# Moving the scaling half of each layer normalisation behind the next piece of VectorE work

**Profiler page.** How to read it: one execution, slowest core, us unless ns; L and a number is a source line. 1 busy time by engine, 2 the same in 40 slices (tenths; PEclk the granted TensorE clock), 3 DMA queues, 4 the chain that set the end, 5 groups by cost and what they waited for, 6 DMA issues and landing times. The chain is left out here.

```text
span 933.4 us, 16405 instructions
## 1 busy us (share of the span) xinstructions
PE 752.8 (81%) x5660; PEld 505.1 (54%) x5660; DVE 593.9 (64%) x1394; ACT 409.2 (44%) x840; POOL 173.4 (19%) x212
## 2 busy tenths in 40 slices
PE   3567768887888887788998999997587876788997
PEld 2334444464677777643554444444354553677896
DVE  4656654276665364858689879675767645753454
ACT  1123343304353447754675565552144434643453
POOL 4100100121303121051221011111411004003113
PEclk9779997998997899987999999997789885787998
DMA  9600000060212430020000000000023101013433
GB/s 298 221 1 2 1 2 2 1 252 1 68 54 91 125 105 19 18 59 6 3 4 5 4 6 5 6 4 1 1 108 109 55 2 46 18 58 113 131 102 103
DMA packets 37276, 51.54 MB, mean 55 GB/s; under 512 B 8383, under 2 KB 31679, under 8 KB 36930
## 3 DMA queue, kind: packets, MB, share of 16 engines
q1 hardware_dynamic: 34126, 42.10, 13.6%
q0 software_dynamic: 3072, 8.39, 2.9%
HBM read 36.45 MB, written 17.04 MB: 57 GB/s over the span
## 5 line engine op out<-in xcount | busy, mean ns | idle before, releaser
L1288 ACT ACTIVATE s_mega<-bank 128x512 f32<-128x512 f32 x128 | 76.2, 600 | 62.3 <-PE bank L1730 60.9
L1114 ACT ACTIVATE s_mega<-bank 128x512 f32<-128x512 f32 x96 | 56.9, 597 | 105.3 <-PE bank L1468 56.4
L2154 DVE TENSOR_TENSOR s_mega<-s_mega 128x512 f32<-128x512 f32 x128 | 86.7, 695 | 9.1 <-ACT s_mega L1288 8.5
L1877 DVE TENSOR_REDUCE s_mega<-bank 128x2 f32<-128x512 f32 (+1 forms) x96 | 64.7, 687 | 39.0 <-PE bank L1439 23.1
L2018 DVE TENSOR_TENSOR s_mega<-bank,s_mega 128x176 f32<-128x176 f32 x84 | 28.4, 339 | 91.0 <-ACT s_mega L1154 84.7
L2080 DVE SCALAR_TENSOR_TENSOR s_mega<-s_mega,s_convw 128x256 f32<-128x256 f32 x144 | 64.1, 486 | 0.6
L1631 PE MATMUL bank<-s_ident,s_mega 128*88 128x128 f32 x168 | 35.7, 297 | 29.0 <-DVE s_mega L2018 29.0
L1358 PE MATMUL bank<-s_mega 128*32 128x128 f32 x1024 | 55.9, 291 | 2.4 <-DVE s_mega L2154 2.4
L1728 PE MATMUL bank<-s_maskt,s_identb 128*128 128x512 bf16 x128 | 50.4, 393 | 5.8 <-ACT s_mega L1288 4.3
L1154 ACT ACTIVATE s_mega<-bank 128x176 f32<-128x176 f32 x84 | 27.0, 321 | 62.8 <-PE bank L1621 45.9
L980 POOL DMA_INDIRECT xd<-s_xn,s_pos x32 | 34.4, 1076 | 96.2 <-issue 96.2
(11 more groups left out here) (264 smaller groups left out, 1955.5 us busy)
## 6 DMA issues: line engine op xcount, KB each, us to landing
s_mega<-xd SPq DMA_DIRECT2D x60, 128.0 KB, 2.0
yd<-s_mega SPq DMA_DIRECT2D x60, 128.0 KB
s_wrawF<-in_wF SPq DMA_DIRECT2D x10, 608.0 KB, 5.7
s_wrawC<-in_wC SPq DMA_DIRECT2D x9, 608.0 KB, 10.3
xd<-in_zeros SPq DMA_DIRECT2D x2, 1920.0 KB, 18.0
s_mega<-in_win SPq DMA_DIRECT2D x1, 2112.0 KB, 9.7
s_x<-in_x SPq DMA_DIRECT2D x4, 256.0 KB, 5.0
s_mega<-in_ctxT SPq DMA_DIRECT2D x1, 1024.0 KB, 10.0
```

The source lines that it names most:

```text
L1114: a.activation(PT[:, p % NPT, :], AR[n % 3][:, :], ACT.Exp).then_inc(a_read, 1)
L1288: a.activation(M[k % NM], S[k % 2][:, :], ACT.Exp).then_inc(e_read, 1)
L1877: v.tensor_reduce(nM[:, q, h0:h0 + heads], V[n % 2][:, :].rearrange("p (h k) -> p h k", h=heads), AX.X, ALU.max, negate=True).then_inc(v_r ...
L2154: v.tensor_tensor(m, m, CBs[:, u % 2, hg // (NV // NG):NG:NG // HG, :], ALU.mult).then_inc(m_ready, 1)
```

**Starting point.**

| what | value |
|---|---|
| time, median of 3 (lowest to highest) | 931.84 us (930.76 to 933.68) |
| the profiled execution: its time, its span | 935.21 us, 933.4 us |
| TensorE busy (matmul), share of the span | 752.8 us, 81% |
| VectorE busy | 593.9 us, 64% |
| ScalarE busy | 409.2 us, 44% |
| GpSimd busy | 173.4 us, 19% |
| L929, GpSimd's power, one of 24 | 701 ns |
| 195 to 245 us (second half of B): TensorE, VectorE busy | 42.71, 31.79 us of 50 |
| 330 to 640 us (mostly D): TensorE, VectorE busy | 282.60, 241.74 us of 310 |
| 640 to 805 us (mostly E): TensorE, VectorE busy | 118.31, 100.77 us of 165 |

**Reference program.**

```python
x = x + attn(layernorm(x))            # A
x = x + token_experts(layernorm(x))   # B
x = x + top2_experts(layernorm(x))    # C
x = x + ssd_mixer(layernorm(x))       # D
x = x + context_attn(layernorm(x))    # E
x = x + top2_experts_2(layernorm(x))  # F
# layernorm: (x - mean) / sqrt(var + 1e-5) over the 256 features of a token
```

**Modification.** The step `ln` on VectorE is cut before the wait for `rstd`; the wait and the scaling become a step of their own, `xn`. A pass over the finished list puts each `xn` after the next step of a kind in `BETWEEN`, or, when a step comes first that has to have it (its own `lt`, another `ln`, a `send`, and some of E), directly ahead of that one. GpSimd, TensorE and ScalarE keep their orders; only VectorE has a part in `xn`.

```diff
+BETWEEN = ("s", "mul", "tap", "gu", "bat", "comb")
...
-    return steps
+    return scaled_later(steps)
+
+
+def scaled_later(steps):
+
+    out, waiting = [], []
+    for step in steps:
+        kind, s, i = step
+        for w in list(waiting):
+            needs = kind in ("ln", "send") or (kind == "lt" and (s, i) == w[1:]) or (
+                kind == "qkv_split" and s == w[1] == "E" and i[0] == w[2]) or (kind == "switch" and s == "E")
+            if needs:
+                out.append(w)
+                waiting.remove(w)
+        out.append(step)
+        if kind in BETWEEN:
+            out.extend(waiting)
+            waiting = []
+        if kind == "ln":
+            waiting.append(("xn", s, i))
+    return out + waiting
...
                     v.tensor_scalar(ve[:, c, :], mv[:, c, :, 1], EPS, None, ALU.add).then_inc(ve_ready, 1)
+                elif kind == "xn":
+                    n = ln_index(s, i)
+                    c = n % 2
                     dve.wait_ge(rstd_ready, n + 1)
```

**Estimate beforehand.** TensorE was taken as the fullest engine, with a VectorE-TensorE chain bounding the second half of B. Lateness of 1.6 + 5.3 us less 4 us gained gave +2.9 us: 935 us, range 930.5 to 939 us.

**Outcome.** The kernel now needs 0.71% more time.

The changed kernel takes 943.5 us at the median against 933.8 us; the ratio is 1.0071 (95% interval 1.0048 to 1.0094), so it is slower by 0.7%, about 6.6 us. The profiled execution took 944.68 us, its span is 942.8 us.

A forecast was written before the change was run, and what follows sets the result against it.

The forecast's parts named there:

- The direction: Whole kernel: slower, by 2.9 us in sum; chance 0.53 of slower by over 0.3%, 0.13 of faster by over 0.3%.
- the place of the loss: Stage B, where no `BETWEEN` kind occurs: scalings of B3 and C1 fall behind other VectorE work, turns 1.6 and 5.3 us later.
- the idle time there: Second half of B: TensorE idles while C1's turn comes 5.3 us later, with gate and next up projection behind it.
- the waits filled elsewhere: Outside B: some 16 VectorE waits for GpSimd's power, about 16 us, filled with other work; a quarter, 4 us, gained.

**Why the prediction was wrong.**

The direction was right, and so were the place of the loss and the idle time there. What failed is two terms of the sum: the clock behind the idle was left out, and the waits filled elsewhere were put too high. So 940.4 us (933.76 x 1.0071) lies above a range that ended at 939 us, and 6.6 us stand where the sum had 2.9 us.

**The main cause: three scalings at the end of stage B (of sequence 3 for B, of 0 and 1 for C) were put behind work that itself waits for TensorE.** Moved alone, they make the kernel slower by 1.44% (1.02 to 1.86%). Put back, with every other move kept, they leave a ratio of 1.0026, not clear of 1. The traces, matched instruction by instruction, say the same: from 193 us to the start of the down projection at the end of B TensorE lost 11.2 us against the kernel before in the changed kernel, 11.3 us with these three alone moved, and nothing with them put back. One of them does most of it: with the scaling of C's sequence 1 alone behind the masking of an up projection, the kernel is 1.45% (0.79 to 2.11%) slower.

**The place and the idle time: right.** The prediction said that the scaling of C's sequence 1 would fall behind the masking and hold TensorE's transposition (the turn), the gate and the next up projection back by 5.3 us. The turn came 12.64 us behind the turn before it, in place of 7.33: 5.3 us. For the scaling of B's sequence 3 it said 1.6 us, and at its turn TensorE went from 1.3 us ahead of the kernel before to 0.4 us behind it: 1.7 us. TensorE's waits for a scaling grew from 11.9 to 18.9 us over the span, against a predicted 6.9 us more.

**The term that was left out: the clock behind the idle.** The prediction priced the moved instructions and took all that follows at its old durations. But TensorE stood without work for 5.14 us, and in a window of 11.5 us from the last of that idle on it was granted 0.55 of its clock, mostly 1.2 GHz, where it had the full 2.4 GHz before. The turn took 1.08 us (0.60 before), the gate 3.55 (1.92), the up projection 9.21 (7.11): 4.2 us more. So the stretch from the turn before to the down projection cost 9.5 us, not 5.3, and with the 1.7 us of B's sequence 3 that makes the 11.2 us. That the idle lowers the clock at that place was tested in the kernel with the scaling of C's sequence 1 alone moved: with 40 idle-filling transpositions ahead of the late turn, the turn took 0.66 us and the gate 1.92 us. The Trainium skill says what fits this in "TensorE: Matmul & The Clock Gate", Part 1: "the default state is throttled, and activity releases the throttle". This case's trace agrees, with 0.55 behind the idle and 1.00 without it. The filling did not make the kernel faster, though (1.0183 against 1.0145, overlapping intervals): the half clock came elsewhere, with 224.8 us of it in all against 218.3 us.

**The term that was too large: the waits that are filled elsewhere.** The prediction had some 16 of the 24.2 us of VectorE's waits for the power filled outside B, and a gain of 4 us from them. In the trace of the changed kernel 14.3 us are left; with B's three scalings put back 16.7 us, so that 7.5 us were filled outside B. No gain in time is shown for that kernel (+0.26%, from -0.04 to +0.56%). A finer comparison takes out the clock: (1 - mean granted clock) x 2 x span is an execution's time at half clock, and a common fit over 104 executions gives 0.28 us of device time (standard error 0.02) to each us of it. At equal time at half clock the kernel with B's three put back is 2.5 us faster than the kernel before (standard errors 0.6 and 0.5 us), and on a second chip the whole change is 4.0 us faster than B's three moves alone. So a gain of 2 to 4 us from the order seems to be there, and about as much goes in half clock. That last part is worked out from a fit and not isolated.

**The sum.** At equal half clock the moves in B cost about 8 us and the others give back 2.5 to 4; the whole change comes to 3.9 to 5.2 us (937.7 and 938.6 against 933.8 and 933.4 us); the prediction had 6.9 - 4 = 2.9. Then the executions of the changed kernel spent some 10 us more at half clock (210.5 and 215.2 in place of 200.2 and 205.5 us in the sets of runs), at 0.28 us each 2.8 us. The 4.2 us inside B are divided between these two parts, in what shares the fit does not tell. In the traces the clock decides outside B too: TensorE loses another 6.3 us from B's down projection to 525 us (granted 0.86 in place of 0.91) and wins 6.9 us in E and F (0.88 in place of 0.84), so that the profiled execution ends 9.1 us behind; a second trace of the changed kernel gives 6.3 and 6.6 us.

The Trainium skill, in "TensorE: Matmul & The Clock Gate", Terms, puts the penalty at the throttled time times (1 - K/N), K/N being the granted share of the clock; for half clock that is an estimate of half a us to each us. This case's runs give 0.28 (standard error 0.02), which is less. TensorE was busy in 160.9 of the 202.7 us at half clock in the trace of the kernel before, which by the same estimate makes 0.40; the rest of the difference stays open.

**What stays open.** Every variant had about 10 us or more of additional half clock over the kernel before on the same chip, those that leave B alone too (213.1 and 216.2 us in place of 200.2). Some of it lies at the end of stage D, where the half clock also came in a trace of a kernel that moves nothing there. Why the grant falls more often in these orders was not found out. A rival cause, that the scalings moved in C and D themselves cost the 6 us that the changed kernel's trace loses there, got no support from the traces: with those moves alone the same stretch lost 0.9 us, and with every move but B's three it lost nothing (295.1 us, 295.5 before). The time with the moves in C and D alone (+0.04 to +0.73%) does not exclude a part of it.

**What to carry to other kernels.**

When a step is put "behind one more piece of other work", look up what that piece waits for: behind work that waits for the very engine which the step feeds, two engines take turns; here a wait of 0.81 us on VectorE became 5.14 us of idle on TensorE. Check in particular the places where the list holds no piece of the wanted kind and the fallback puts the step directly ahead of its reader. Price an idle stretch of TensorE by what follows it as well: here 5.3 us of lateness drew another 4.2 us behind it, for the same instructions at half clock.

**What the runs showed of the hardware.**

- One idle stretch of 5.14 us was followed by half clock in each of the four profiled executions that had it: twice of the changed kernel, and of the kernels with the scaling of C's sequence 1 alone and with B's three scalings alone moved (gate 3.55 us in each); with 0.69 us of idle in its place the gate took 1.92 us.
- What half clock costs here depends on what runs in it. The kernel before also had half clock near this place (a granted clock of 0.84 from 226 to 248 us), but part of it lay under the 4.18 us in which TensorE waited for the masking anyway, as the window from 226 to 229.4 us shows; after the change it lay on gate and up projection.

```profile
226.00:229.40 3.40, 0.00 (x0) 0.00 (x0) 3.37 (x5) 3.40 (x4) 1.66 (x1) 0.73 0.00 0
```

- Filling the idle with work nobody reads repaired the clock at that place (1.00 over the filled stretch) and not the time.
